# Quantised feed-forward: which engine quantises and scales, and in which turn the second half of a tile's work stands

**Profiler page.** The page is one execution under the profiler, slowest core; times in us unless marked ns, Lnnn a source line. Parts: engine busy times, 40 slices in busy tenths (PEclk is TensorE's granted clock), DMA queues, the critical chain, the costliest instruction groups (busy, mean ns, idle before and its releaser), DMA issues. The chain is left out here.

```text
span 4876.8 us, 60588 instructions
## 1 busy us (share of the span) xinstructions
PE 3978.9 (82%) x18094; PEld 2724.8 (56%) x18094; DVE 3197.0 (66%) x7291; ACT 1963.3 (40%) x4207; POOL 484.1 (10%) x631
## 2 busy tenths in 40 slices
PE   6566566667667647779999999889998999999999
PEld 3354445445545442436666676734444777777776
DVE  4999999999999965966666665634445333333333
ACT  5344444444444314854444444455653111111112
POOL 1111111111111111010000000001111000000000
PEclk7666666666666658998989898999999999999999
DMA  0000000000000001010000000000003000000001
GB/s 20 6 8 8 10 7 7 8 10 7 8 7 10 5 7 68 0 35 1 1 1 1 1 0 1 16 6 1 0 0 130 9 9 1 9 9 9 9 5 65
DMA packets 53168, 62.94 MB, mean 13 GB/s; under 512 B 6335, under 2 KB 34545, under 8 KB 52160
## 3 DMA queue, kind: packets, MB, share of 16 engines
q1 hardware_dynamic: 50816, 58.99, 3.6%
q0 software_dynamic: 1024, 0.28, 0.2%
q10 hardware_dynamic: 1088, 0.84, 0.1%
HBM read 43.29 MB, written 16.25 MB: 12 GB/s over the span
## 5 line engine op out<-in xcount | busy, mean ns | idle before, releaser
L2637 DVE TENSOR_TENSOR mesa_far_products<-mesa_far_products 128x128 f32<-128x128 f32 (+22 forms) x656 | 403.5, 615 | 3.3
L2629 DVE TENSOR_TENSOR mesa_far_products<-mesa_U 128x1760 f32<-128x1760 f32 (+3 forms) x224 | 401.6, 1793 | 0.0
L1779 DVE TENSOR_REDUCE nsa_top<-nsa_scores 128x4 f32<-128x256 f32 (+2 forms) x384 | 181.9, 529 | 209.4 <-PE nsa_scores L1498 209.4
L2120 PE MATMUL mesa_bank<-mesa_v,mesa_weights 128*128 128x16 f32 x1024 | 186.0, 324 | 75.7 <-DVE mesa_weights L2566 57.7
L2069 PE MATMUL mesa_bank<-mesa_kk,all_x 128*128 128x136 f32 x1024 | 212.0, 370 | 43.6 <-issue 36.0
L2120 PEld LDWEIGHTS mesa_bank<-mesa_v,mesa_weights 128*128 128x128 f32 x1024 | 183.8, 273 | 111.3 <-DVE mesa_weights L2566 85.0
L2078 PE MATMUL mesa_bank<-mesa_identity,mesa_k_beta 128*128 128x128 f32 x64 | 21.2, 434 | 272.9 <-ACT mesa_solution L2228 272.9
L2053 PE MATMUL mesa_bank<-mesa_log_f_upto,mesa_after 128*128 128x512 f32 x256 | 223.7, 971 | 4.9 <-ACT all_x L2280 4.6
L2069 PEld LDWEIGHTS mesa_bank<-mesa_kk,all_x 128*128 128x128 f32 x1024 | 192.3, 268 | 63.1 <-issue 61.3
L2280 ACT ACTIVATE all_x<-mesa_bank 128x512 f32<-128x512 f32 x128 | 76.0, 597 | 359.0 <-DVE mesa_weights L2566 319.7
L1528 PE MATMUL nsa_out<-nsa_v_comp_before_tile,nsa_probT 128*128 128x34 f32 x1024 | 204.7, 283 | 2.9 <-ACT nsa_prob_selT L1616 2.9
(11 more groups left out here) (488 smaller groups left out, 9906.8 us busy)
## 6 DMA issues: line engine op xcount, KB each, us to landing
x_out<-all_x SPq DMA_DIRECT2D x16, 512.0 KB, 7.7
all_x<-x_out SPq DMA_DIRECT2D x15, 512.0 KB, 7.6
mesa_x_chunk<-in_x SPq DMA_DIRECT2D x32, 128.0 KB, 2.5
mesa_x_residual<-in_x SPq DMA_DIRECT2D x32, 128.0 KB, 2.6
x_out<-mesa_wo_out SPq DMA_DIRECT2D x32, 128.0 KB, 2.2
x_out<-ffn_x_tile SPq DMA_DIRECT2D x7, 512.0 KB, 3.1
ffn_h_w<-in_h1T SPq DMA_DIRECT2D x3, 1024.0 KB, 11.9
ffn_h_w<-in_h2T SPq DMA_DIRECT2D x3, 1024.0 KB, 14.2
```

What stands on the lines that cost most here:

```text
L1779: dve.tensor_reduce(mx[:, u, r, :], S_[:, :, cols], AX.X, ALU.max).then_inc(s["max_done"], 1)
L2120: mm = pe.matmul(bk[7][:, h * DH:(h + 1) * DH], pm[:, d % 2, j * L:(j + 1) * L], vs[:, u, q, h * DH:(h + 1) * DH], start=d == 0 and j == 0 ...
L2629: a = step(dve.tensor_tensor(far_p[:, 0:rows * size, :].rearrange("p (i j) s -> p i j s", i=rows), U[:, 0:rows, r:DH + 1, :], U[:, r, 0:ro ...
L2637: a = step(dve.tensor_tensor(far_p[:, 0:half * size, :], far_p[:, 0:half * size, :], far_p[:, (left - half) * size:left * size, :], ALU.add))
```

**Starting point.**

| | us |
|---|---|
| median of three runs (4874.28 to 4883.08) | 4882.15 |
| the profiled execution | 4878.82 |
| its span | 4876.8 |
| this stage's steady part, 1962 to 2124 us | 162.00 |
| in it VectorE busy (397 instructions) | 145.64 |
| in it ScalarE busy (205) | 131.20 |
| in it TensorE busy (900), granted clock 0.97 | 121.11 |
| in it GpSimd busy (22) | 8.82 |
| one turn (L1229 starts at 2039.64 and 2044.86) | 5.22 |
| VectorE: `quant_h` L1247, `quant_x` L1218, one of each | 0.683, 0.286 |
| VectorE: `back_x` L1211, `back_h` L1240, one of each | 0.199, 0.195 |
| GpSimd: `copy_x` L1184, 128x256 f32 | 0.401 |

**Computes.**

```python
def _weight_quant(w):
    scale = 1.0 / jnp.clip(jnp.mean(jnp.abs(w)), 1e-05)
    wq = jnp.clip(jnp.round(w * scale), -1.0, 1.0) / scale
    return w + jax.lax.stop_gradient(wq - w)

def _act_quant(x):
    scale = 127.0 / jnp.clip(jnp.max(jnp.abs(x), axis=-1, keepdims=True), 1e-05)
    xq = jnp.clip(jnp.round(x * scale), -128.0, 127.0) / scale
    return x + jax.lax.stop_gradient(xq - x)

def _bitlinear(x, w):
    return jnp.einsum('bsi,oi->bso', _act_quant(x), _weight_quant(w))
gate = jax.nn.silu(_bitlinear(x, w_gate))      # 256 -> 1024
up = _bitlinear(x, w_up)                       # 256 -> 1024
return _bitlinear(gate * up, w_down)           # 1024 -> 256
```

**Change tried.**

`quant_x`, `quant_h`, `back_x` and `back_h` go from VectorE to GpSimd; `scale_o` goes from ScalarE to VectorE. In turn k the output product `down` stays that of tile k-2 but becomes the last piece of TensorE's list, behind `turn_o`; `scale_o`, `turn_o` and `add` become those of tile k-3; ScalarE's `copy_hq` becomes that of tile k-2 and stands ahead of `round_x`. The waits of `down`, `copy_hq` and `turn_x` stay as they were. There is one more turn at the end.

```diff
@@ -975,9 +975,9 @@
     hm = st.sb("h_scales", [P, X, 4])
     names = ("here ident_here consts wsum_done wtot_done wm_done wscale_done wr_done wc_done wq_done x_copied x_turned xmax xstep xscaled xr_done xq_done xq_turned "
              "xqT_done gu_done silu_done h_done hmax hstep hscaled hr_done hq_done h_turned hqT_done down_done o_done o_turned "
-             "added h_half").split()
+             "added h_half carrier").split()
     s = {n: st.sem(n) for n in names}
-    FIRST, LAST = -4, N + 1
+    LAST = N + 2
 
     def cols(n):
         return bass.ts(n, TT)
@@ -1073,12 +1073,12 @@
                 mm.then_inc(s["o_turned"], 1)
 
             def step(k, j):
-                down(k - 2)
                 turn_x(k + 4, j)
                 turn_xq(k + 2)
                 gate_up(k + 1, (j + 1) % X)
-                turn_o(k - 2)
                 turn_hq(k - 1)
+                turn_o(k - 3)
+                down(k - 2)
 
             pe.wait_ge(s["ident_here"], ONE + 16)
             pe.wait_ge(s["consts"], ONE + 4)
@@ -1135,21 +1135,12 @@
                 act.wait_ge(s["down_done"], ONE + n)
                 act.copy(hqT[:], ps_h[:]).then_inc(s["hqT_done"], 1)
 
-            def scale_o(n, u):
-                if tile(n):
-                    return
-                act.wait_ge(s["down_done"], ONE + n + 1)
-                act.wait_ge(s["hscaled"], ONE + n + 1)
-                act.wait_ge(s["o_turned"], ONE + n)
-                act.activation(o[:], ps_o[:, 0, :], ACT.Copy, scale=hm[:, u, 3:4]).then_inc(s["o_done"], 1)
-
             def step(k, j):
+                round_h(k - 1, (j - 1) % X)
+                copy_hq(k - 2)
                 round_x(k + 3, (j + 3) % X)
-                round_h(k - 1, (j - 1) % X)
-                scale_o(k - 2, (j - 2) % X)
                 copy_xq(k + 2, (j + 2) % X)
                 silu(k + 1, (j + 1) % X)
-                copy_hq(k - 1)
 
             def round_w(k):
                 act.wait_ge(s["wscale_done"], ONE + 1)
@@ -1183,11 +1174,51 @@
                     pool.wait_ge(s["x_turned"], n - X + 1 + ONE)
                 pool.tensor_copy(xc[:, u, :, :], xf[:, :, cols(n)]).then_inc(s["x_copied"], 1)
 
+            def back_x(n, u):
+                if tile(n):
+                    return
+                pool.wait_ge(s["xstep"], ONE + 2 * n + 1)
+                pool.sem_inc(s["carrier"], 1)
+                pool.tensor_scalar(xm[:, u, 3:5], wmean[:, 0:2], xm[:, u, 1:2], None, ALU.mult).then_inc(s["xscaled"], 2)
+
+            def back_h(n, u):
+                if tile(n):
+                    return
+                pool.wait_ge(s["hstep"], ONE + 2 * n + 1)
+                pool.sem_inc(s["carrier"], 1)
+                pool.tensor_scalar(hm[:, u, 3:4], hm[:, u, 1:2], wmean[:, 2:3], None, ALU.mult).then_inc(s["hscaled"], 1)
+
+            def quant_x(n):
+                if tile(n):
+                    return
+                pool.wait_ge(s["xr_done"], ONE + n + 1)
+                pool.wait_ge(s["xq_turned"], ONE + n)
+                pool.sem_inc(s["carrier"], 1)
+                pool.tensor_scalar(xq[:], xr[:], -MAGIC, 127.0, ALU.add, ALU.min).then_inc(s["xq_done"], 1)
+
+            def quant_h(n):
+                if tile(n):
+                    return
+                pool.wait_ge(s["hr_done"], ONE + n + 1)
+                pool.wait_ge(s["h_turned"], ONE + n)
+                pool.sem_inc(s["carrier"], 1)
+                pool.tensor_scalar(hq[:], hr[:], -MAGIC, 127.0, ALU.add, ALU.min).then_inc(s["hq_done"], 1)
+
+            def step(k, j):
+                if not tile(k + X):
+                    copy_x(k + X, j)
+                back_h(k - 1, (j - 1) % X)
+                back_x(k + 3, (j + 3) % X)
+                quant_h(k - 1)
+                quant_x(k + 3)
+
             for n in range(X):
                 copy_x(n, n)
-            with pool.Fori(0, N // X - 1) as i:
-                for j in range(X):
-                    copy_x(X * i + X + j, j)
+            pool.wait_ge(s["wm_done"], ONE + 1)
+            for n in range(X - 1):
+                back_x(n, n)
+                quant_x(n)
+            steps(pool, step)
 
         @block.vector
         def _(dve):
@@ -1203,19 +1234,6 @@
                 dve.wait_ge(s["x_turned"], ONE + n + 1)
                 dve.tensor_reduce(xm[:, u, 0:1], ps_x[:], AX.X, ALU.max, apply_absolute_value=True).then_inc(s["xmax"], 1)
                 scales(n, xm[:, u, :], s["xmax"], s["xstep"])
-
-            def back_x(n, u):
-                if tile(n):
-                    return
-                for k in range(2):
-                    dve.tensor_scalar(xm[:, u, 3 + k:4 + k], xm[:, u, 1:2], wmean[:, k:k + 1], None, ALU.mult).then_inc(s["xscaled"], 1)
-
-            def quant_x(n):
-                if tile(n):
-                    return
-                dve.wait_ge(s["xr_done"], ONE + n + 1)
-                dve.wait_ge(s["xq_turned"], ONE + n)
-                dve.tensor_scalar(xq[:], xr[:], -MAGIC, 127.0, ALU.add, ALU.min).then_inc(s["xq_done"], 1)
 
             def gated(n, u):
                 if tile(n):
@@ -1234,17 +1252,13 @@
                 dve.tensor_reduce(hm[:, u, 0:1], h[:, u % 2, :], AX.X, ALU.max, apply_absolute_value=True).then_inc(s["hmax"], 1)
                 scales(n, hm[:, u, :], s["hmax"], s["hstep"])
 
-            def back_h(n, u):
+            def scale_o(n, u):
                 if tile(n):
                     return
-                dve.tensor_scalar(hm[:, u, 3:4], hm[:, u, 1:2], wmean[:, 2:3], None, ALU.mult).then_inc(s["hscaled"], 1)
-
-            def quant_h(n):
-                if tile(n):
-                    return
-                dve.wait_ge(s["hr_done"], ONE + n + 1)
-                dve.wait_ge(s["h_turned"], ONE + n)
-                dve.tensor_scalar(hq[:], hr[:], -MAGIC, 127.0, ALU.add, ALU.min).then_inc(s["hq_done"], 1)
+                dve.wait_ge(s["down_done"], ONE + n + 1)
+                dve.wait_ge(s["hscaled"], ONE + n + 1)
+                dve.wait_ge(s["o_turned"], ONE + n)
+                dve.tensor_scalar(o[:], ps_o[:, 0, :], hm[:, u, 3:4], None, ALU.mult).then_inc(s["o_done"], 1)
 
             def add(n):
                 if tile(n):
@@ -1255,12 +1269,9 @@
 
             def step(k, j):
                 gated(k, j)
-                back_h(k, j)
-                quant_h(k - 1)
-                quant_x(k + 3)
+                scale_o(k - 3, (j - 3) % X)
                 scale_x(k + 4, j)
-                back_x(k + 4, j)
-                add(k - 2)
+                add(k - 3)
 
             def clip_w(k):
                 dve.wait_ge(s["wr_done"], ONE + k + 1)
@@ -1276,18 +1287,11 @@
             dve.tensor_scalar(wmean[:], ps_o[:, 0, 0:3], 1e-5, None, ALU.max).then_inc(s["wm_done"], 1)
             dve.wait_ge(s["wm_done"], ONE + 1)
             dve.reciprocal(wscale[:], wmean[:]).then_inc(s["wscale_done"], 1)
-            back_x(0, 0)
-            quant_x(0)
             scale_x(1, 1)
-            back_x(1, 1)
             clip_w(0)
-            quant_x(1)
             scale_x(2, 2)
-            back_x(2, 2)
             clip_w(1)
-            quant_x(2)
             scale_x(3, 3)
-            back_x(3, 3)
             clip_w(2)
             steps(dve, step)
     st.close()
```

**Predicted.** A ring of waits through VectorE, TensorE and ScalarE was to set the turn at 6.13 us, 0.9 over 5.22: 26 us over some 29 turns plus 3 for start and last turn, giving 4911 us, range 4896 to 4938.

**Outcome.** The edit cost 0.97% of the run time.

The changed kernel takes 4924.66 us (median of four runs, 4913.29 to 4934.71) against 4879.32 us for the kernel before (also the median of four). The ratio is 1.0097, 95% interval 1.0073 to 1.0121: 0.97% or 45 us slower. The profiled execution, the fastest of the four at 4913.29 us, has a span of 4911.5 us.

A forecast was written before the change was run, and what follows sets the result against it.

The forecast's parts named there:

- VectorE bounds the stage before: Stage before the change: VectorE works through its list almost without a pause, and a turn takes 5.22 us.
- The figure of about 4.4 us for VectorE alone: VectorE's turn after the change: 0.68 + 0.29 + 0.60 us removed, one scaling of 0.4 us added, about 4.4 us needed.
- The ring and its pieces: Add, `down`, copy, `round_x`, `turn_x`, gate and up, `turn_hq`, `turn_o` in series across three engines: 6.13 us a turn.
- the hand-over between engines: Passing work from one engine to the next within the ring: four times about 0.05 us a turn.
- The clock: TensorE, idle for longer in each turn, might be granted less clock; covered by the upper part of 4896 to 4938 us.
- The ends: The stage's start and the added last turn: an estimated 3 us more.
- 26 + 3 = 29 us: Stage loss: 0.9 us a turn over some 29 turns is 26 us, plus 3 for start and added last turn.
- GpSimd: GpSimd has room: quantising 128x1024 takes 1.5 to 2.5 us, with more than 4 us from the rounding to `turn_hq`.
- The other side: If the inner values' copy did not hold up `round_x`: about 4.75 us a turn, 4868 us; chance of faster 0.06.

**Why the prediction was right in its way and short in its size.**

The main cause of the measured 45 us is a ring of waits that the new order closes through the lists of three engines, VectorE, TensorE and ScalarE. The output product of a tile waits for the previous tile's add; the copy of the turned inner values waits for the output product; on ScalarE the rounding of x stands behind that copy; and the first transposition of TensorE's next turn waits for this rounding. Shown: with the new order alone, all quantising left on VectorE, the kernel took 4925.6 us, as with the whole change (4924.7); with the rounding of x also put ahead of the copy it took 4888.5, against 4877.6 for the kernel before. Within these 45 us the ring costs twice: about 1.1 us in every turn, and about another 1.4 us in every third or fourth one, because there TensorE, idle for 2.4 us of each turn, runs at the lower clock for a part of it. With the rounding of x ahead of the copy those long turns are gone.

- That VectorE bounds the stage before at 5.22 us a turn and is no longer the limit after: right. After, it is idle for 1.26 to 2.99 us a turn ahead of the add. The figure of about 4.4 us for VectorE alone is not what its own terms give: 5.22 less 0.68, 0.29 and 0.60, plus 0.4, is 4.05. Either is far below the ring, so the forecast does not rest on it.
- The ring and its pieces: right. The predicted 6.13 us a turn is measured as 6.34 to 6.41 from add to add in the 17 turns at full clock. The term that was too small is the hand-over between engines. Four of 0.05 us were taken; a turn of 6.35 us shows 0.15 from the add to the output product, 0.10 to the copy, 0.10 from the rounding to the transposition and 0.15 to the next add, 0.50 together instead of 0.20. The other terms came out 0.08 us smaller together.
- The clock: put into the upper part of the range, and not into the sum. This is the larger miss. Seven turns took 7.74 to 7.78 us from add to add, 1.4 more than the others, about 10 us together. The mean granted clock from 1962 to 2120 us fell from 0.98 to 0.92 (0.78 and 0.77 in turns of 7.68 and 7.49 us). It is a consequence of the ring: with the new order alone it was 0.92 too; with the rounding of x ahead of the copy it was 0.99 where GpSimd quantises and 1.00 where VectorE does. (With the new engines in the old order, where another ring leaves TensorE waiting, it was 0.86.) In the ring TensorE stands idle for about 0.7 us ahead of the output product and about 1.7 ahead of the first transposition, in every turn. In a low stretch the four gate products took 1.91 instead of 1.03 us, and these lie on the ring.
- The ends: 3 us were allowed. Measured: the start 1.0 us earlier, the emptying 3.6 us longer (16.7 against 13.1).
- So instead of 26 + 3 = 29 us the stage lost 43.0: some 40 over its turns and 2.6 at its ends. The forecast of 4911 us had the direction and about two thirds of the loss from the right mechanism. That the measured 4924.7 lies inside the range of 4896 to 4938 is due to its upper part, which was kept for the clock.
- GpSimd: the conclusion held, the size did not. Its quantising of 128x1024 was estimated at 1.5 to 2.5 us from its copy of 256 columns in 0.40; it took 3.64, and 128x256 took 1.06. A copy is no measure for an instruction that adds, clips and writes bf16. It still ended 1.5 us before the transposition that needs it (2070.52 and 2072.05 us), and from 1985 to 2140 us that transposition waited for it once in 23 times, for 0.5 us, so it did not set the turn. The Trainium skill, "GPSIMD Engine Reference", section 4.1, has elementwise work with one input at roughly line rate on GpSimd. The trace does not agree: 3.64 us against 0.68 on VectorE is 5.3 times as long.
- The other side, 4868 us and a turn of about 4.75 us if the copy did not hold up the rounding: wrong, and shown so. With exactly that hold taken away the changed kernel took 4900.2 us. (The pieces that it names add up to 4.44 us, 4.64 with four hand-overs of 0.05, and not 4.75; the difference is too small to matter here.) GpSimd's five pieces stand back to back there, 5.88 us a turn, more than VectorE's old 5.22. With this list on GpSimd no order can win; the prediction's estimate left GpSimd's list out, because the quantising there had been taken as 1.5 to 2.5 us.

The two parts are also not additive. The new engines in the old order cost 56 us (4933.6 against 4877.6), the new order with the old engines 48, and both together 45. The time of the new engines alone is not clearly above that of the whole change (its four runs reach from 4923.4 to 4941.4, the others from 4913.3 to 4934.7), but its stage ends 18.6 us later. Quantising in 3.64 us closes another ring there (quantise, turn, copy, round x, round h), 7.18 us long. The later copy hides the slow quantising, and closes the ring above in doing so.

**What to carry to other kernels.**

When pieces are moved to another turn of a software pipeline, walk each wait through the lists, including the pieces that only stand ahead in an engine's list: a wait at the end of one turn that feeds a piece near the head of the next closes a ring, whatever the busy shares say. Then try the exchange of neighbours before anything larger; here, with the new order alone, putting the rounding of x ahead of the copy was worth 37 us. Before unloading a full engine, sum the receiver's whole list with durations of the same operation and types: if it is longer than the turn there is now, the change can't win. And price idle gaps on TensorE twice, once as time and once as clock.

**What the runs showed of the hardware.**

- GpSimd's subtract-and-clip from f32 to bf16 took 1065 ns for 256 columns and 3636 for 1024, (3636 - 1065) / 768 = 3.35 ns a column; on VectorE 286 and 683 ns, 0.52 a column. With one column on GpSimd a product took 307 ns, on VectorE 195.
- The 3.64 us did not depend on what VectorE did beside it: the 32 instructions took 3635 to 3637 ns, the same (3634 to 3637) in the kernel with the new engines and the old order, where VectorE's work lies otherwise against them. The Trainium skill, "Perfetto Trace Analysis", section "Optimizing Scalar/DVE Operations", says that the two engines share an SBUF read port, so that moving work between them might not help. In these runs no slowing of that kind shows in this instruction; what did not help was its own duration.
- Each fourth turn is longer, before too (5.5 against 5.22), and 5.7 against 5.24 with the new order and the rounding of x ahead of the copy. The loop bodies hold four turns; that the branch of the loop is the cause was not tried.
- The same later stages take several microseconds more or less from one profile to the next (the first to the last maximum of the sparse attention 910 us before, 904 after, 920 with the new order alone and the rounding of x first), so the size of an effect in one stage is better read at that stage's end than from one span.
